# Rows of the expert tiles: a slot table and gathers in place of scatters, and adds into the output in place of a final gather and sum

**Trace summary.** The page is one execution under the profiler, slowest core; times in us unless marked ns, Lnnn a source line. Parts: engine busy times, 40 slices in busy tenths (PEclk is TensorE's granted clock), DMA queues, the critical chain, the costliest instruction groups (busy, mean ns, idle before and its releaser), DMA issues.

```text
span 1605.9 us, 29557 instructions
## 1 busy us (share of the span) xinstructions
PE 1299.7 (81%) x12278; PEld 588.0 (37%) x12279; DVE 648.0 (40%) x935; ACT 1022.5 (64%) x1255; POOL 128.9 (8%) x156
## 2 busy tenths in 40 slices
PE   7859999999996996309759999999993419999960
PEld 4323333333333443208423333333331305666640
DVE  4454554354445456794542123223226502222213
ACT  4549999999993335860369999999991102222210
POOL 1130000000000000000230000000000160000026
PEclk9979999999997997659879999999996559999995
DMA  7572231221110001003180000100005221111114
GB/s 270 210 263 75 87 95 53 83 73 53 53 42 1 1 0 43 0 14 118 45 296 31 30 15 2 42 2 2 2 2 234 101 95 37 46 46 46 46 46 137
DMA packets 46307, 113.89 MB, mean 71 GB/s; under 512 B 4761, under 2 KB 24857, under 8 KB 44986
## 3 DMA queue, kind: packets, MB, share of 16 engines
q1 hardware_dynamic: 39528, 92.48, 16.7%
q0 software_dynamic: 6368, 18.94, 3.6%
q10 hardware_dynamic: 290, 0.70, 0.1%
HBM read 70.68 MB, written 41.74 MB: 70 GB/s over the span
## 4 chain that ended last, share of the span: by engine, by line
PE 75%; DVE 8%; ACT 7%; POOL 4%; issue 3%; DMA 3%; DVEq 0%; POOLq 0%; SPq 0%; ACTq 0%
PE ps L680 23%; PE ps L693 21%; PE ps L839 9%; PE ps L788 5%; PE ps L856 4%; PE ps L806 3%; ACT streams L1034 2%; POOL xs L515 2%; POOL arena L530 2%; PE ps L707 2%; PE ps L566 2%; PE ps L609 1%; DMA arena<-stack_q 1%; PE ps L635 1%; PE ps L848 1%
## 5 line engine op out<-in xcount | busy, mean ns | idle before, releaser
L1034 ACT ACTIVATE streams<-ps 128x1024 f32<-128x1024 f32 x832 | 765.5, 1267 | 8.8 <-PE ps L680 8.2
L680 PE MATMUL ps<-arena 99*32 99x512 bf16 x6656 | 465.7, 383 | 13.8 <-DMA arena<-stack_q 13.7
L693 PE MATMUL ps<-streams,arena 128*32 128x512 f32 x3328 | 431.1, 593 | 1.0 <-ACT streams L1034 1.0
L680 PEld LDWEIGHTS ps<-arena 99*32 99x32 bf16 x6656 | 154.3, 96 | 419.4 <-ACT streams L1034 223.7
L839 PE MATMUL ps<-arena,streams 128*128 x312 | 142.8, 601 | 2.5 <-ACT streams L1102 2.5
L693 PEld LDWEIGHTS ps<-streams,arena 128*32 128x32 f32 x3328 | 101.6, 111 | 87.2 <-ACT streams L1034 2.8
L1324 DVE COPY streams<-ps 128x512 f32<-128x512 f32 x32 | 22.1, 691 | 274.6 <-PE ps L693 274.6
L1580 DVE TENSOR_TENSOR streams<-ps,streams 128x512 f32<-128x512 f32 x39 | 27.0, 692 | 224.3 <-ACT streams L1115 224.3
L1327 DVE RECIPROCAL streams<-streams 128x512 f32<-128x512 f32 x32 | 107.3, 3353 | 1.1
L1115 ACT ACTIVATE streams<-ps 128x512 f32<-128x512 f32 x39 | 23.3, 597 | 122.8 <-PE ps L839 122.8
L788 PE MATMUL ps<-streams 128*128 128x512 f32 x192 | 85.7, 608 | 3.0 <-ACT streams L1053 3.0
(11 more groups left out here) (218 smaller groups left out, 1193.9 us busy)
## 6 DMA issues: line engine op xcount, KB each, us to landing
arena<-stack_q SPq DMA_DIRECT2D x8, 1584.0 KB
arena<-stack_k SPq DMA_DIRECT2D x8, 1287.0 KB
stage<-in_mask_Bx1xSxS_if SPq DMA_DIRECT2D x16, 400.5 KB, 3.2
stage<-in_mask_Bx1xSxS_if SPq DMA_DIRECT2D x16, 400.0 KB, 3.2
stack_q<-w_ffn SPq DMA_DIRECT2D x8, 768.0 KB, 4.2
xs<-w_ffn POOLq DMA_DIRECT2D x1, 4992.0 KB, 19.2
streams<-xs SPq DMA_DIRECT2D x39, 128.0 KB, 2.0
ys<-w_in POOLq DMA_DIRECT2D x39, 128.0 KB, 2.0
```

What stands on the lines that cost most here:

```text
L680: last = mm(ps[32 * c:32 * c + 32, 2 * b + i, :], k_stack[0:STACK + NPART, blk, h, at:at + 32], q_ring[0:STACK + NPART, qb % 2, h, :], sta ...
L693: last = mm(ps[32 * i:32 * i + 32, 6 + g % 2, :], v_aug[:, k, g // 2 * 4 + i, g % 2 * DK:g % 2 * DK + 32], ring[:, (2 * t + i // 2) % RING ...
L1034: nc.scalar.activation(ring[:, n % RING, :], ps[:, 2 * (n % 3):2 * (n % 3) + 2, :].rearrange("p b n -> p (b n)"), ACT.Exp, scale=DK ** -0. ...
```

**Starting point.**

| | us |
|---|---|
| time, median of 3 runs | 1609.74 (1606.87 to 1939.47) |
| the profiled execution's own time | 1607.49 |
| its span in the profile | 1605.9 |
| PE busy in the span | 1299.7 (81%) |
| ACT busy | 1022.5 (64%) |
| DVE busy | 648.0 (40%) |
| POOL busy | 128.9 (8%) |
| chain of waits: POOL at line 515 (scatters) | 2% of the span |
| chain of waits: POOL at line 530 (gathers) | 2% of the span |

**Reference program.**

```python
skip = x                                     # x: layernorm of the residual stream
xn = rms_norm(x, norm_scale)
scores = (xn @ w_router.T).astype(jnp.float32)            # 8 experts
scores_topk, idx = jax.lax.top_k(scores, TOP_K)           # TOP_K = 2
weights = jax.nn.softmax(scores_topk, axis=-1)
...
up = moe_linear(xf, ids, w_up)               # each (token, choice) by its expert
u, gate = jnp.split(up, 2, axis=-1)          # 2 x 512
h = u * jax.nn.silu(gate)
down = moe_linear(h, ids, w_down)            # 512 -> 256
down = down.reshape(B, S, TOP_K, D)
out = jnp.sum(down * weights[..., None].astype(down.dtype), axis=-2)
return out + skip
...
x = x + _L1_ffn_ref(_layernorm(x, axis=-1), ...)
```

**Modification.**

- The clearing of `xs`, the scatters, the loads of tiles, `ys` and the final gathers and sums go. The residual plus `x` is stored to the output's rows before routing (and once more to 128 spare rows behind them), the normalised tokens to `x_dram`.
- A table from slot to row is made: from one-hot rows of the slot within its tile (`slot_hot`) and of the tile (`tile_hot`) in bf16, 32 matmuls sum token numbers into PSUM. Empty slots read row 0 and write to the spare rows. A second group of 32 matmuls makes the table of weights, in three bf16 parts.
- Each tile's rows are fetched by one indirect DMA into one of four buffers; each tile's result is scaled by its slots' weights as it is copied from PSUM, and one indirect DMA per tile adds it to the output in HBM. Each add waits for the one before.
- The tiles' matmuls and their order on PE stay.

```diff
@@ sync
-            sp.wait_ge(sem("dispatched"), 16 * 2 * T)
...
-            load_slots(NT - 1, (NT - 1) % 2)
-            for g in range(QB):
-                sp.wait_ge(sem("summed"), TB * (g + 1))
-                sp.dma_start(out[:, TB * g:TB * g + TB, :], x_res[:, TB * g:TB * g + TB, :]).then_inc(sem("out_stored"), 16)
+            sp.wait_ge(sem("rows_made"), 1)
+            sp.dma_start(rows(out[0:S]), x_res[:, :, :]).then_inc(sem("out_stored"), 16)
+            sp.dma_start(out[S:S + P], x_res[:, 0, :]).then_inc(sem("out_stored"), 16)
+            sp.wait_ge(sem("rows_made"), 2)
+            sp.dma_start(rows(x_dram), xr).then_inc(sem("rows_stored"), 16)
+            sp.wait_ge(sem("out_stored"), 32)
+            sp.wait_ge(sem("y_added"), 16 * NT)
@@ gpsimd
-            pool.dma_start(xs_dram.rearrange("(j p) d -> p j d", p=P), zeros.unsqueeze(1).to_broadcast([P, NT, D])).then_inc(sem("slots_cleared"), 16)
-            pool.wait_ge(sem("slots_cleared"), 16)
-            pool.wait_ge(sem("placed"), 1)
-            for t in range(T):
-                for k in range(2):
-                    nc.gpsimd.indirect_dma_start(xs_dram[:, :], bass.IndirectOffsetOnAxis(place[:, k * T + t:k * T + t + 1], 0),
-                                                 xr[:, t, :], None).then_inc(sem("dispatched"), 16)
...
+            def gather(j):
+                if j >= 4:
+                    pool.wait_ge(sem("slots_turned"), j - 3)
+                nc.gpsimd.indirect_dma_start(xs_nat[j % 4], None, x_dram[:, :], bass.IndirectOffsetOnAxis(from_row[:, j:j + 1], 0)).then_inc(sem(f"slots_loaded_{j % 4}"), 16)
+
+            def add_rows(j):
                 pool.wait_ge(sem("y_copied"), j + 1)
+                if j:
+                    pool.wait_ge(sem("y_added"), 16 * j)
+                nc.gpsimd.indirect_dma_start(out[:, :], bass.IndirectOffsetOnAxis(to_row[:, j:j + 1], 0), y_nat[j % 2], None,
+                                             compute_op=ALU.add).then_inc(sem("y_added"), 16)
+
+            pool.wait_ge(sem("slots_known"), 1)
+            pool.wait_ge(sem("rows_stored"), 16)
+            for j in range(4):
+                gather(j)
+            pool.wait_ge(sem("out_stored"), 32)
+            for j in range(NT):
+                if j + 4 < NT:
+                    gather(j + 4)
+                add_rows(j)
@@ tensor
+                for q in range(4):
+                    pe.wait_ge(sem("slot_hot"), q + 1)
+                    for m in range(T // 2 * q, T // 2 * (q + 1)):
+                        last = mm(ps[:, 7, 0:2 * NT], slot_hot[:, m, :], tile_value[:, m, :, :].rearrange("p i n -> p (i n)"), start=m == 0, stop=m == 2 * T - 1)
+                last.then_inc(sem("slots_summed"), 1)
...
+                def weight_table():
+                    pe.wait_ge(sem("tile_value"), 5)
+                    for m in range(2 * T):
+                        last = mm(ps[:, 7, 2 * NT:5 * NT], slot_hot[:, m, :], tile_weight[:, m, :, :].rearrange("p i n -> p (i n)"), start=m == 0, stop=m == 2 * T - 1)
+                    last.then_inc(sem("slots_summed"), 1)
...
+                turn_slots(0, 1)
+                weight_table()
+                four(0)
@@ scalar, copy_y
-                        act.wait_ge(sem(f"y_stored_{b}"), 16 * (j // 2) if isinstance(j, int) else 8 * (j - b))
-                    nc.scalar.copy(y_nat[b], ps[:, 6 + b, 0:D]).then_inc(sem("y_copied"), 1)
+                        act.wait_ge(sem("y_added"), 16 * (j - 1))
+                    if isinstance(j, int) and j == 0:
+                        act.wait_ge(sem("slots_known"), 2)
+                    weight = slot_weight[:, j:j + 1] if isinstance(j, int) else slot_weight[:, ds(j, 1)]
+                    nc.scalar.activation(y_nat[b], ps[:, 6 + b, 0:D], ACT.Copy, scale=weight).then_inc(sem("y_copied"), 1)
@@ vector, route()
-                step(v.tensor_copy(place, place_f.rearrange("p k t -> p (k t)")))
+                step(v.tensor_scalar(tile_of, place_f.rearrange("p k t -> p (k t)"), 1.0 / P, -127 / 256, ALU.mult, ALU.add))
+                step(v.tensor_scalar(tile_of, tile_of, MAGIC, MAGIC, ALU.add, ALU.subtract))
+                step(v.scalar_tensor_tensor(slot_of, tile_of, -float(P), place_f.rearrange("p k t -> p (k t)"), ALU.mult, ALU.add))
+                step(v.tensor_tensor(tile_hot, tile_of.unsqueeze(2).to_broadcast([P, 2 * T, NT]), tile_row.unsqueeze(1).to_broadcast([P, 2 * T, NT]), ALU.is_equal))
+                v.tensor_scalar(tile_value[:, :, 1, :], tile_hot, place[:, 0:1], None, ALU.mult).then_inc(sem("tile_value"), 1)
+                v.tensor_tensor(by(tile_value[:, :, 0, :]), by(tile_hot), token1.unsqueeze(1).unsqueeze(3).to_broadcast([P, 2, T, NT]), ALU.mult).then_inc(sem("tile_value"), 1)
+                dve.wait_ge(sem("tile_value"), 2)
+                for q in range(4):
+                    m = slice(T // 2 * q, T // 2 * (q + 1))
+                    v.tensor_tensor(slot_hot[:, m, :], slot_of[:, m].unsqueeze(2).to_broadcast([P, T // 2, P]), lane.unsqueeze(1).to_broadcast([P, T // 2, P]),
+                                    ALU.is_equal).then_inc(sem("slot_hot"), 1)
...
+                dve.wait_ge(sem("slots_summed"), 1)
+                step(v.tensor_copy(slot_weight, ps[:, 7, 0:NT]))
...
+                v.tensor_copy(to_row, slot_pad).then_inc(sem("slots_known"), 1)
+                dve.wait_ge(sem("rows_stored"), 16)
+                for i in range(3):
+                    v.tensor_tensor(tile_weight[:, :, i, :], tile_hot, weight_part[:, i, :].unsqueeze(2).to_broadcast([P, 2 * T, NT]), ALU.mult
+                                    ).then_inc(sem("tile_value"), 1)
...
@@ vector, moe()
-                for g in range(QB):
-                    dve.wait_ge(sem(f"gathered_{g}"), 16 * 2 * TB)
...
```

More of the change, by code:

```diff
@@ L68 @@
 PIECES = ((0, 801), (801, 800))
-SIZES = {"ident": P, "ones": P, "bias": 4 * DC, "bv_pad": HG, "half": 2, "wrT": DC * E, "ns_col": DC, "magic": 2, "rank": E, "head_of": DC * H}
+SIZES = {"ident": P, "ones": P, "bias": 4 * DC, "bv_pad": HG, "half": 2, "wrT": DC * E, "ns_col": DC, "magic": 2, "rank": E, "head_of": DC * H, "lane": P, "tile_row": NT, "token1": T, "pad_row": 1, "place": 1}
 CONST = {n: (sum(list(SIZES.values())[:i]), size) for i, (n, size) in enumerate(SIZES.items())}
@@ L165, in decoder @@
         magic = const("magic")
+        lane, tile_row, token1, pad_row, place = (const(n) for n in ("lane", "tile_row", "token1", "pad_row", "place"))
         rank = const("rank")
@@ L232, in decoder @@
         spare = w_ffn[:, T * D:]
-        before, ones_sq, zeros = spare[:, 0:P], spare[:, P:2 * P], spare[:, 2 * P:2 * P + D]
+        before, ones_sq = spare[:, 0:P], spare[:, P:2 * P]
         slots = flat.rearrange("p (b n) -> p b n", b=2)
-        xs_nat = [slots[:, b, 0:D] for b in range(2)]
+        xs_nat = [slots[:, i % 2, (0, 3 * HID)[i // 2]:(0, 3 * HID)[i // 2] + D] for i in range(4)]
         xsT = [slots[:, b, D:2 * D].rearrange("p (c n) -> p c n", c=DC) for b in range(2)]
@@ L249, in decoder @@
         place_f = room[:, R0:R0 + 2 * T].rearrange("p (k t) -> p k t", k=2)
-        place = room[:, R0 + 2 * T:R0 + 4 * T].bitcast(I32)
         count = room[:, R0 + 4 * T:R0 + 4 * T + 5 * E].rearrange("p (i e) -> p i e", i=5)
-        y_of = region(0, 2 * T * D).rearrange("p (t k d) -> p t k d", t=T, k=2)
+        R0 += 4 * T + 5 * E
+        tile_of, slot_of = (room[:, R0 + 2 * T * i:R0 + 2 * T * i + 2 * T] for i in range(2))
+        R0 += 4 * T
+        slot_weight, slot_f, slot_pad = (room[:, R0 + NT * i:R0 + NT * i + NT] for i in range(3))
+        from_row, to_row = (room[:, R0 + NT * i:R0 + NT * i + NT].bitcast(I32) for i in (3, 4))
+        R1 = DC * S
+        slot_hot = streams[:, R1:R1 + T * P].bitcast(BF16).rearrange("p (m n) -> p m n", n=P)
+        R1 += T * P
+        tile_hot = streams[:, R1:R1 + T * NT].bitcast(BF16).rearrange("p (m n) -> p m n", n=NT)
+        tile_value = streams[:, R1 + T * NT:R1 + 3 * T * NT].bitcast(BF16).rearrange("p (m i n) -> p m i n", i=2, n=NT)
+        tile_weight = w_ffn[:, 0:3 * T * NT].bitcast(BF16).rearrange("p (m i n) -> p m i n", i=3, n=NT)
+        R0 += NT * 5
+        rest = room[:, R0:R0 + 2 * T]
+        weight_part = room[:, R0 + 2 * T:R0 + 5 * T].bitcast(BF16).rearrange("p (i m) -> p i m", i=3)
         ps = ctx.enter_context(nc.psum_tensor("ps", [P, 8, 512], F32))
@@ L280, in decoder @@
                       lambda b: bank(b, 512).rearrange("p (r n) -> p r n", r=2), wdownT[:, 4:6, :]))
-        xs_dram = nc.dram_tensor("xs", [NT * P, D], F32, kind="Internal").ap()
-        ys_dram = nc.dram_tensor("ys", [NT * P, D], F32, kind="Internal").ap()
+        x_dram = nc.dram_tensor("x_rows", [S, D], F32, kind="Internal").ap()
         mask_t = a["mask_Bx1xSxS2_if1"].rearrange("a b (t p) k -> p (a b t) k", p=P)
@@ L437, in _, with rows @@
             sp.dma_start(wdT, a["w_down"]).then_inc(sem("experts_loaded"), 16)
-            def load_slots(j, b):
```

(94 more changed lines are left out.)

**After the run.** Change in run time: -4.2%.

| | before | after |
|---|---|---|
| time, median, us | 1608.57 | 1540.9 (1539.11 to 1540.94, 4 runs) |
| ratio | | 0.9581, 95% interval 0.9564 to 0.9597 |
| span of the profiled execution, us | 1605.9 | 1538.9 |
| slot numbers final, until the first up/gate matmul | 48.1 | 20.1 |
| first up/gate matmul, until the last y copy | 232.2 | 230.9 |

The account below looks back on a forecast made before the run. The prediction took PE to bound the tiles at 5.82 us each, with idle time at both ends to cut. From 1609.7 us it took 26 us at the lead-in and 44 us at the end: 1540 us, range 1522 to 1572.

Parts of the forecast that it names:

- The tiles stay PE-bound at 5.82 us each: Expert tiles: PE is the limit, 5.82 us from one tile to the next, 39 tiles; the chained adds stay hidden.
- The lead-in: Final slot numbers to first tile, 46.7 us before: table and gathers replace 32 scatters, first tile starts about 26 us earlier.
- seven products on DVE: Ahead of the tiles: tile_hot and two tile_value of 1248 elements take 4.2 us, four slot_hot of 1024 take 4.6.
- The end: After the final y copy: only the last two adds remain, about 8 us in place of 52, 44 us saved.
- The feared side: Adds per tile: landing in 8 us makes tiles 9.3 us, kernel about 1676 us; slower by over 2% given 0.08.

**Why the prediction was right, and the term that was off.**

The forecast was 1540 us (1522 to 1572); the kernel takes 1540.9 us against 1608.6 before. The main cause: PE was idle at both ends of the expert tiles, for 32 scatters ahead of them and for 32 gathers, sums and stores behind them, and the change cuts both. From the final slot numbers to the first up/gate matmul 48.1 us became 20.1, and from the last copy of a result to the end 52.3 became 13.3. Each half was built alone: table and gathers alone gave 28.1 us, weighted adds into the output alone 36.7 us, together 64.8 of the 67.7 us. In the traces, counted from the final slot numbers to the end of the span, the halves save 30.2 and 38.0 us, 68.2 together, and the whole change 68.3: the two savings add up. What the medians lack lies ahead of the slot numbers and in the spread of the runs (1577.3 to 1581.7 us for table and gathers alone).

- **The tiles stay PE-bound at 5.82 us each: right.** From the first up/gate matmul to the last y copy 232.2 us became 230.9. The add per tile (1.57 us of POOL, 3.8 us to land) and the gather per tile are hidden.
- **The lead-in, "about 26 us earlier": right in size.** The first up/gate matmul starts 26.7 us earlier. Row numbers were forecast for 1287 and were final at 1287.0, the first gather for 1291 and PE had it at 1291.14; the weight matmuls, estimated at 3 us, took 3.35. One piece was cheaper than forecast: the `tensor_scalar` on bf16 took 0.55 us where its two like-sized neighbours took 1.46, and the slots came 1.3 us later than in the trace of before. (By the forecast's own 1.08 ns an element its seven products on DVE come to 8.5 us, where it wrote 4.2 + 4.6; they took 8.1.)
- **The end, "about 8 us in place of 52: 44 us saved": mis-sized.** It took 13.3 us, so 39.0 us were saved. The two adds behind the last copy were sized nearly right: the last one starts at 1530.57 and lands 3.8 us later, 8.8 us behind the start of the copy, with a link of 4.46 us inside the 3.7 to 4.8 that the forecast had put together from a plain scatter. What it left out is the close of the program, 4.5 us behind that landing: GpSimd's closing drain runs for 8.3 us, until 1538.6, and the span ends at 1538.9. With overwriting in place of adding (link 3.17 us, end 2.9 us shorter) the drain ends 5.1 us behind the last landing, in the kernel before only 0.7 us behind the landing of its last store, so that no row of before showed this term. Why the drain takes this long stays open.
- **Why the total still came out within 1 us:** the forecast took 70 us from a median of 1609.7; measured were 67.7 us from 1608.6. The missing 5 us at the end were offset by 1.3 us in the tiles, 0.7 in the lead-in, 1.1 in the starting point and 0.7 between medians and spans. That these cancel is chance: the mechanism held, the agreement to 1 us is luck.
- **The feared side, an add that paces the tiles at 9.3 us each: real, but not reached.** Adding every result twice made two links of 8.6 us the pace of the tiles, and the kernel took 1650.4 us. With one add 1.4 us or more of each 5.82 us are spare. That the adds wait for each other is needed where two tiles hold the same token's row: the Trainium skill, "DMA: Bandwidth & Descriptors", section "Rules for kernel authors", says that an accumulate reads its destination and writes it later, so that another write in between is lost. No run here tried adds without the wait.
- **Not named in the forecast: how far ahead the gathers are issued.** The gathers share POOL's in-order queue with adds that wait for PE. With each gather issued three tiles ahead in place of four, PE waited 2.4 us a tile on average and the kernel took 1682.9 us, slower than before the change. Issuing four ahead, for which there is a fourth row buffer, is what lets the change pay.

The size of that last loss was itself underestimated (1615 us forecast). The loop from one add to the next closes through the down matmuls, and in most tiles these ran slower: 3.22 us for eight in place of 1.89 behind a wait of 2.46 us, at a granted clock of 0.83 over the stretch in place of 1.00, a mix of the levels 2.4 and 1.2 GHz. In four tiles of the same run they took 1.89 us, and the loop 8.3 us in place of 9.9 on average. The Trainium skill, "TensorE: Matmul & The Clock Gate", section "What's actually happening", names these two levels and says that the lower one is the default, which activity of PE releases; the trace agrees, in that the matmuls right behind the wait are the slow ones.

**What to carry to other kernels.**

Price the stretches in which the bounding engine stands idle ahead of and behind a loop by themselves: here 32 issues in a row on GpSimd, 1.27 us each, at either end were 81 us in all, and spreading one DMA over each tile hid them. Where an in-order queue carries both what the loop waits for and what waits for the loop, count how many steps ahead each is issued; one step too few turned 68 us of gain into 74 us of loss. Price the end up to the last engine's close, not up to the last landing: here 4.5 us lay between the two. An operation that no row shows (an accumulating DMA) is best forecast with bounds from its nearest relative and a margin against the pace of the loop: here 4.3 to 4.5 us against 5.82.

**What the runs showed of the hardware.**

- An accumulating indirect DMA of 128 rows of 1 KB costs GpSimd 1.54 to 1.58 us to issue and lands in 3.8 us; the plain one to the same rows 0.97 to 0.99 and 2.4 us.
- GpSimd's issues can slow down beside DVE: with the scatters running while DVE built the tables, four of them took 1.55 to 2.10 us in place of 0.97. The Trainium skill, "SBUF — State Buffer", section "Who interferes with whom", says that DVE and GpSimd share one pair of SBUF ports, and that a DVE operation with two SBUF inputs is in the way of a GpSimd instruction that reads SBUF; the slow issues overlap such operations, but so does one that took 0.97 us, and no run here took them apart.
- A `tensor_scalar` on 1248 bf16 elements a partition took 0.55 us, a `tensor_tensor` of the same size and type 1.46 us.
- 3.35 us of small bf16 matmuls ahead of the tiles cost less than their length: the first tile's eight up/gate matmuls took 4.71 us behind them and 6.12 us without them, as the clock (0.50 in the stretch of the weight matmuls, 0.81 in the next 5 us) rose earlier. In the kernel with the adds alone the first tile took 3.69 us behind the same weight matmuls.
- In each of the seven kernels traced here the span ends 0.2 to 0.3 us behind the end of GpSimd's closing drain. In the changed kernel that drain ends 6.5 us behind the end of the last issue and 4.2 us behind the last landing; with plain writes 6.6 and 5.1 us, with the adds alone 5.2 and 3.0, with every result added twice 3.1 and 0.9. What sets its length stays open.
